# One more contraction row in the two scoring passes of a stacked attention kernel

## The diff under test

The stacks grow from 66 to 67 rows. Row 64 is zero in the queries and one in the keys, the maxima move to rows 65 and 66, the maximum pass contracts over rows 0 to 64 and the exponential pass over rows 0 to 66. The fill of ones in the keys covers three rows, and ScalarE fills rows 64 to 66 of the queries with zeros once at the start (as 32-bit words, half as many elements). The first load of maxima and TensorE's start wait for both fills.

```diff
--- before.py
+++ after.py
@@ -23,6 +23,7 @@
 CB = D // AD
 TH = P // ROWS
 QB = POS // P
+K_MAX, K_EXP = 65, 67
 RB = 4
 AHEAD = 5
 TB = S // P
@@ -183,8 +184,8 @@
         rot = sb("rot", [P, 2, 2, D])
         parts = sb("parts", [P, 2, 2, CB, 2 * AD], F16)
         turned = sb("turned", [P, 2, 2, POS], F16)
-        qs = sb("qs", [4 * AD + 2, RB, TH, POS], F16)
-        ks = sb("ks", [4 * AD + 2, RB, TH, POS], F16)
+        qs = sb("qs", [K_EXP, RB, TH, POS], F16)
+        ks = sb("ks", [K_EXP, RB, TH, POS], F16)
         vs = sb("vs", [P, RB, TH * QB, 2 * AD])
         rowmax = sb("rowmax", [P, 2, TH * QB])
         maxparts = sb("maxparts", [TH * QB, 2, 2, P], F16)
@@ -316,10 +317,11 @@
                     for dst, lo, hi, src in ((qs, 0, 4, twice), (ks, 0, 2, k2), (ks, 2, 3, k2[AD:2 * AD]), (ks, 3, 4, k2[0:AD])):
                         sp.dma_start(dst[lo * AD:hi * AD, ahead.slot, :, :].rearrange("p g n -> p (g n)"), src).then_inc(done, 16)
                 if near.inside():
-
+                    if isinstance(near.it, int) and near.n == 0:
+                        sp.wait_ge(keys_padded, 2)
                     wait(sp, maxlo_ready, rows_count)
                     for w in range(2):
-                        sp.dma_start(qs[4 * AD + w:4 * AD + w + 1, near.slot, :, :].rearrange("o g n -> o (g n)"),
+                        sp.dma_start(qs[K_MAX + w:K_MAX + w + 1, near.slot, :, :].rearrange("o g n -> o (g n)"),
                                      maxparts[:, near.slot2, w, :]).then_inc(maxrow_loaded[near.slot], 16)
 
             sp.wait_ge(consts, CONSTS)
@@ -523,8 +525,10 @@
             act.wait_ge(consts, 2)
 
             nc.scalar.activation(warm[:], eps_t[:], ACT.Sqrt).then_inc(warmed, 1)
-            rows = ks[4 * AD:4 * AD + 2].rearrange("p r g n -> p (r g n)")
-            nc.scalar.activation(rows, wts.ones[4 * AD:4 * AD + 2, 0:1].broadcast_to([2, RB * TH * POS]), ACT.Copy).then_inc(keys_padded, 1)
+            rows = ks[4 * AD:K_EXP].rearrange("p r g n -> p (r g n)")
+            nc.scalar.activation(rows, wts.ones[4 * AD:K_EXP, 0:1].broadcast_to([K_EXP - 4 * AD, RB * TH * POS]), ACT.Copy).then_inc(keys_padded, 1)
+            zeros = qs[4 * AD:K_EXP].rearrange("p r g n -> p (r g n)").bitcast(F32)
+            nc.scalar.activation(zeros, wts.ones[4 * AD:K_EXP, 0:1].broadcast_to([K_EXP - 4 * AD, RB * TH * POS // 2]), ACT.Copy, scale=0.0).then_inc(keys_padded, 1)
             layer_norm_roots(nc, act, m, 1, 0, TB)
 
             act.wait_ge(ln_steps, LN_STEPS)
@@ -598,7 +602,7 @@
         def _(pe):
             pe.wait_ge(consts, CONSTS)
             pe.wait_ge(padded, PADS)
-            pe.wait_ge(keys_padded, 1)
+            pe.wait_ge(keys_padded, 2)
 
             def max_unit(t, n):
                 i, h = MAX_UNITS[n]
@@ -609,8 +613,8 @@
                 for k in range(2):
                     g = 2 * h + k
                     o = ps_max[n % 2][:, k, 0:P * (i + 1)]
-                    nc.tensor.matmul(o, qs[0:4 * AD, t.slot, g, P * i:P * (i + 1)],
-                                     ks[0:4 * AD, t.slot, g, 0:P * (i + 1)], start=True, stop=False)
+                    nc.tensor.matmul(o, qs[0:K_MAX, t.slot, g, P * i:P * (i + 1)],
+                                     ks[0:K_MAX, t.slot, g, 0:P * (i + 1)], start=True, stop=False)
                     last = nc.tensor.matmul(o[:, P * i:P * (i + 1)], ident16[:], mask_qk[:], start=False, stop=True)
                 last.then_inc(max_scored, 1)
 
```

## The computation

```python
qh = q.reshape(b, 16, s, 16)      # x after a layer norm, b = 8, s = 512
kh = k.reshape(b, 16, s, 16)      # ctx_1024
vh = v.reshape(b, 16, s, 16)      # ctx_1024
qh, kh = _apply_rope(qh, cos, sin), _apply_rope(kh, cos, sin)
scores = jnp.einsum('bhqd,bhkd->bhqk', qh, kh) / math.sqrt(16)
scores = jnp.where(causal, scores, jnp.finfo(scores.dtype).min)
out = jnp.einsum('bhqk,bhkd->bhqd', jax.nn.softmax(scores, axis=-1), vh)
x = x + out.reshape(b, s, 256)
```

## The kernel as it stood

| what | value |
|---|---|
| median of 3 runs | 1425.12 us (1423.48 to 1425.43) |
| profiled execution, span | 1419.5 us |
| attention, end of its last exponential | about 734 us |
| granted TensorE clock, 200 to 300 us | 0.50 |
| in those 100 us: TensorE, VectorE, ScalarE, GpSimd busy | 97.83, 57.42, 40.01, 28.45 us |
| L612 over 64 rows, 512 products | 217.6 us busy; idle before 111.5 us, 101.1 of it for DMA ks<-scratch |
| L629 over 66 rows, 512 products | 206.1 us busy; idle before 2.4 us |
| L614, L630 mask products, 512 each | 145.0, 139.6 us busy |
| scratch write issued, two successive tiles | at 333.67 and 354.66 us |
| fill of the two rows of ones (ScalarE L527, 2x8192) | 2.32 us, lasting 7.03 us |
| first square root of the layer norm (ScalarE L160) | at 10.16 us, after 0.82 us for VectorE |

### One profiled run, no edit

The page is one execution under the profiler, slowest core; times in us unless marked ns, Lnnn a source line. Parts: engine busy times, 40 slices in busy tenths (PEclk is TensorE's granted clock), DMA queues, the critical chain, the costliest instruction groups (busy, mean ns, idle before and its releaser), DMA issues. The chain is left out here.

```text
span 1419.5 us, 19695 instructions
## 1 busy us (share of the span) xinstructions
PE 1154.4 (81%) x6110; PEld 557.9 (39%) x6110; DVE 928.4 (65%) x1506; ACT 657.4 (46%) x1208; POOL 408.5 (29%) x382
## 2 busy tenths in 40 slices
PE   0367989999998989999985798887679998855766
PEld 0122333333333333333332365564356666542223
DVE  6555565565565565565556587775657889796987
ACT  3023343443443443443354565545565555546871
POOL 4222323323323323323110354441053333200026
PEclk9996555555555565555576899998879998877977
DMA  8123211211211211211200000002000000000003
GB/s 257 39 63 83 53 39 41 52 38 41 52 40 39 50 39 41 52 40 41 53 1 1 1 1 1 0 1 68 5 1 1 1 1 0 1 0 1 0 16 103
DMA packets 100165, 48.14 MB, mean 34 GB/s; under 512 B 72056, under 2 KB 95224, under 8 KB 100104
## 3 DMA queue, kind: packets, MB, share of 16 engines
q1 hardware_dynamic: 34056, 43.19, 10.6%
q10 hardware_dynamic: 66048, 4.20, 2.9%
HBM read 34.26 MB, written 12.58 MB: 33 GB/s over the span
## 5 line engine op out<-in xcount | busy, mean ns | idle before, releaser
L569 ACT ACTIVATE probs<-ps_exp,tile_scale 128x512 f32<-128x512 f32 x320 | 218.5, 686 | 416.3 <-PE ps_exp L630 413.5
L375 DVE TENSOR_REDUCE rowmax<-ps_max 128x2 f32<-128x256 f32 (+3 forms) x256 | 206.2, 815 | 307.8 <-PE ps_max L614 306.8
L612 PE MATMUL ps_max<-ks,qs 64*128 64x384 f16 (+3 forms) x512 | 217.6, 425 | 111.5 <-DMA ks<-scratch 101.1
L629 PE MATMUL ps_exp<-qs,ks 66*128 66x384 f16 (+3 forms) x512 | 206.1, 448 | 2.4 <-ACT probs L569 2.3
L367 DVE STREAM_TRANSPOSE turned<-parts 128x1024 f16<-128x1024 f16 x32 | 144.2, 4507 | 7.0 <-POOL parts L491 7.0
L643 PE MATMUL ps_out<-probs,vs 128*32 128x512 f32 (+3 forms) x1024 | 145.9, 685 | 2.3 <-issue 1.3
L614 PE MATMUL ps_max<-mask_qk,ident 128*128 128x128 bf16 x512 | 145.0, 283 | 0.0
L630 PE MATMUL ps_exp<-mask_kq,ident 128*128 128x128 bf16 x512 | 139.6, 300 | 0.0
L612 PEld LDWEIGHTS ps_max<-ks,qs 64*128 64x128 f16 x512 | 51.2, 100 | 211.7 <-issue 115.0
L497 POOL TENSOR_TENSOR att_n<-att,att_rec 128x256 f32<-128x256 f32 x32 | 19.8, 619 | 383.8 <-DVE att_rec L395 383.8
L629 PEld LDWEIGHTS ps_exp<-qs,ks 66*128 66x128 f16 x512 | 65.4, 128 | 123.5 <-issue 113.9
(11 more groups left out here) (339 smaller groups left out, 1986.5 us busy)
## 6 DMA issues: line engine op xcount, KB each, us to landing
scratch<-turned SPq DMA_DIRECT2D x64, 128.0 KB
qs<-scratch SPq DMA_DIRECT2D x32, 256.0 KB
c_sb<-in_ctx SPq DMA_DIRECT2D x8, 512.0 KB, 8.8
x_sb<-in_x SPq DMA_DIRECT2D x8, 512.0 KB, 8.8
vs<-in_ctx ACTq DMA_DIRECT2D x32, 128.0 KB, 4.0
ks<-scratch SPq DMA_DIRECT2D x32, 128.0 KB
ks<-scratch SPq DMA_DIRECT2D x64, 64.0 KB
out<-x_sb SPq DMA_DIRECT2D x8, 512.0 KB, 2.9
```

Source lines behind the costliest of these rows:

```text
L375: nc.vector.tensor_reduce(rowmax[:, t.slot2, :].rearrange("p (g i) -> p g i", i=QB)[:, 2 * h:2 * h + 2, i], ps_max[n % 2][:, :, 0:P * (i + ...
L569: nc.scalar.activation(probs[:, prob_slot(t, e), :], ps_exp[e % 2][:], ACT.Exp, scale=tile_scale[:, t.slot:t.slot + 1]).then_inc(exp_done, 1)
L612: nc.tensor.matmul(o, qs[0:4 * AD, t.slot, g, P * i:P * (i + 1)], ks[0:4 * AD, t.slot, g, 0:P * (i + 1)], start=True, stop=False)
L629: nc.tensor.matmul(o, ks[:, t.slot, g, P * j:P * (j + 1)], qs[:, t.slot, g, P * j:POS], start=True, stop=False)
```

## A guess before measuring

TensorE and a loop between tiles (first maximum unit, reduction, transpose, scratch write, reads) were taken to run almost level. 1425.1 - 16 (27 tiles) - 4 (tail) + 2.7 (set-up) gave about 1408 us, range 1397 to 1422.

## On the chip

The kernel now needs 0.93% less time.

| | before | after |
|---|---|---|
| median | 1424.3 us (1422.81 to 1425.43, 4 runs) | 1410.97 us (1409.99 to 1413.8, 4 runs) |
| ratio, 95% interval | | 0.9907 (0.989 to 0.9924) |
| span of the profiled execution | 1419.5 us | 1412.1 us |
| start of the last exponential of attention | 753.9 us | 747.8 us |
| TensorE busy, 27 tiles (119 to 696, 119 to 692 us) | 544.16 us | 421.49 us |

The change saves 13.3 us.

The account below looks back on a forecast made before the run.

Parts of the forecast that it names:

- The gaps: TensorE, between 64-row maximum products and 128-row mask products: about 0.11 us at each change, 32 per tile, 3.5 us per tile, vanishing with 65 rows.
- Most of it turns into waiting: TensorE between tiles: most of the 3.5 us saved per tile becomes a longer wait for the reads from scratch.
- The period falls by 0.4 us of TensorE excess: Each of 27 tiles: period 21.34 us against about 20.9 us with a wait for the reads, so 0.4 us is saved.
- The loop's own share, 0.2 us: First maximum unit inside the loop between tiles: about 0.2 us less per tile; with the 0.4 us, 16 us over 27 tiles.
- Tail and set-up: Last two tiles, behind the last scratch write, gain some 4 us; the new fill at the start delays the first square root 2.7 us.
- The rival: Loop between tiles: crowded reads slow down, TensorE's gain is all waiting, time 1426 us; a result within 0.2% was given 0.09.

## Review

### Why the prediction was right, and where a term was off

The main cause: the change took three gaps of about 0.11 us out of a loop between tiles that sets the period of attention in most tiles. In that loop TensorE's first maximum unit (two products for row maxima, each with a mask product) is reduced by VectorE, which then transposes the next tile's parts; the DMA queue writes them to a scratch and reads them back, and the next first unit waits for these reads. From a tile's first maximum product to the transpose behind its reduction it took 1.32 us before and 0.98 us after. With only the first maximum unit of each tile over 65 rows the kernel took 1410.4 us (before in the same session: 1422.5 us), as with all (1411.0 us); with only that unit over 64 rows it took 1424.3 us, as before (1424.3 us).

**The gaps.** The forecast was that about 0.11 us goes at each change between a product over 64 rows and one over 128, 3.5 us per tile. Right: maximum product to mask product fell from 0.43 to 0.32 us at 384 columns. With the kernel before merely reordered, so that the row count changes half as often, a unit showed one gap in place of three and the kernel took 1416.3 us (ratio 0.9948). In the trace the next weights now start to load with the product before them; earlier their load started 0.32 us behind the start of a product that streams for 0.21 us. The Trainium skill, "TensorEngine Tiling (Array Packing)", section "Key Properties", says that changing the tiling mode drains TensorE, and its section "Available Configurations" lists a mode of 64 rows beside that of 128. If products over 64 rows run in that mode, which no row of these traces tells, a gap stands at each change and none within one mode; the gaps are where this would put them.

**Most of it turns into waiting.** Right: over 27 tiles the wait of TensorE's products for the reads rose from 29.4 to 122.7 us, from 0.50 to 4.99 us in the median tile.

**The period falls by 0.4 us of TensorE excess.** This step failed. The forecast took 21.34 us as TensorE's pace and 20.9 us as the loop's, and put 0.4 x 27 = 10.8 us on the difference. But the loop was the limit in 20 of 27 tiles, those in which TensorE waited for the reads, and 15 of these had periods of 21.3 to 21.8 us. The forecast's 20.9 us was read from the quicker ones: the eight periods with a wait of over 2 us took 21.4 us in the mean, from 20.7 to 22.5 us. It had the two the other way round: the seven tiles without a wait, whose first products came within about 10.0 us of the reads' issue, were the ones near 21.0 us. And where the loop alone held every tile, with the first unit over 64 rows and the others over 65, the period was 21.5 us in the mean. With the loop opened (the transpose made earlier, for a tile further ahead) and the gaps kept, TensorE at 1.2 GHz needed 20.86 us per tile, half a microsecond below the mean period, so there was no TensorE excess of 0.4 us to take away.

**The loop's own share, 0.2 us.** Mis-sized: 0.34 us, since most tiles run the first unit at a granted clock of 0.50, and the tile that was read, with 1.13 us to the transpose, ran it at 0.73. The two terms together were to give 0.6 x 27 = 16 us; 0.34 x 27 = 9.2 us is what this cause can give there. With only the first unit over 65 rows the 27 periods gave 576.2 - 568.4 = 7.8 us, near that. With all units over 65 rows they gave 576.2 - 573.2 = 3.0 us only: the write took 0.13 us longer in the median tile, and the reads, which vary from 9.7 to 11.4 us, 0.13 us more in the mean. With all but the first unit over 65 rows they took 4.6 us more than before. So, in one traced execution of each, taking the gaps from the other seven units cost the loop some 4.7 us. With them gone, TensorE's faster pace moves the load of the values from 1.97 to 1.63 us behind the issue of the scratch write; the kernel with only the first unit over 65 rows kept it at 1.97 us and the write at 5.12 us. That the one causes the other was not tried alone.

**Tail and set-up.** The tail was to give 4 us: from the last scratch write to the last exponential it took 58.2 us before and 55.8 us after, 2.4 us. But two more kernels with at least 28 of the 32 gaps took 60.5 and 60.9 us, and one with only 4 of them 54.3 us, so 4 us isn't ruled out. The set-up was to cost 2.7 us: the new fill took 3.60 us and the first square root did move from 10.16 to 12.88 us, but the first scratch write only from 31.42 to 32.85 us (32.61 us in the reordered kernel, which has no new fill), and by the fifth tile after is 0.8 us ahead. With both fills kept and the maximum pass back at 64 rows the kernel took 1425.7 us, ratio 1.0005 (0.9983 to 1.0026), so the net cost is not to be told from zero, nor from 2.7 us.

In sum a gain of 17.3 us was forecast (16 + 4 - 2.7) and 13.3 us measured. That the two are near is in part luck: 10.8 us of the forecast stood for an excess that wasn't there, the loop's own share was put too low (5.4 us for 9.2 us), and the slower write and reads were not in the sum. The traced executions show 0.8 us ahead of the fifth tile, 3.0 us in the 27 periods, 2.4 us in the tail and 1.3 us behind it; the other 5.9 us of the 13.3 us are the difference between these two executions and the medians, which no trace divides. The rival, that the loop doesn't shorten because the reads slow down, showed in small: the write's 0.13 us alone gives back over a third of the 0.34 us.

### What to carry to other kernels

Where two limits lie half a microsecond apart, count the tiles in which the one waits for the other and compare the periods of the tiles with a wait and of those without; an engine busy 94% of the time need not be the limit, and a few quick periods are not the loop's mean. A saving counts only where it stands in the loop that closes last: here two products in sixteen brought all of the gain. Opening the loop was worth far more than the change: with one transpose, and the step of ScalarE ahead of it, moved in the order of work, the kernel before went from 1424 to 1322 us and the changed one from 1411 to 1237 us, so that the change was worth 85 us in place of 13. Look for products whose row count goes back and forth across 64, and put equals next to each other, or pad the smaller.

### What the runs showed of the hardware

- Among products with 128 columns of weights, a load was hidden behind the product ahead when both contracted over more than 64 rows, or both over exactly 64. Between 64 and 128 rows it stood bare: 0.11 us more at 1.2 GHz (0.14 us more from an exponential's mask product to a maximum product), and 0.10 us more in the tiles at 2.4 GHz. Going from 64 to 65 rows cost nothing else: 384 columns still stream in 0.32 us.
- The row count isn't the only such step. In the kernel after, from a mask product to the first product that weighs the values (128 rows, 32 columns of weights, put at a column position of its own) it was 0.24 us at 1.2 GHz, where the next product with 128 columns of weights starts 0.11 us behind the mask product:

```profile
326.91 0.31 PE L618 MATMUL ps_max<-mask_qk,ident 128*128 128x128 bf16 x1
327.15 0.20 PEld L647 LDWEIGHTS ps_out<-probs,vs 128*32 128x32 f32 x8 [0.30 <-issue]
327.15 1.08 PE L647 MATMUL ps_out<-probs,vs 128*32 128x256 f32 x8
```

- The granted clock did not follow how busy TensorE was. With the loop opened and gaps kept, tiles in which TensorE was busy throughout stayed at 0.50, while in the kernel after, which waits 4.5 us in the mean tile, the mean over 27 tiles was 0.64 (0.55 before). With the loop opened and the gaps gone it was 0.76 and most other tiles ran at 1.00. In the kernel before, all eight periods with a wait of over 2 us had 0.65 or 0.66, and 18 of the other 19 had 0.50. In the one traced finely, the period from 333.67 us, the rise came first, near 342.4 us with TensorE busy; the wait began at 346.3 us and the clock fell behind it, near 349.4 us. What raises it was not isolated.
